# Layer 0 in plain fp32, its pair products on POOL, and layer 1's partial sums accumulated in ACT's product blocks

### What is the reference?

```python
# e: 1024 samples x 39 features x 16, gathered from 39 tables by ids
x0 = xk = e                                   # (b, f, d)
for W in (f0, f1, f2):                        # each layer has 128 outputs
    z = einsum('bfd,bgd->bfgd', x0, xk)       # reshaped to (b, f*g, d)
    cur = einsum('bpd,pm->bmd', z, W)
    outs.append(cur); xk = cur
z = sum(concatenate(outs, axis=1), axis=-1)   # 3 x 128 values a sample
h = concatenate([z, dense_ctx], axis=1)
h = maximum(h @ W_top1 + b_top1, 0); h = maximum(h @ W_top2 + b_top2, 0)
y = h @ W_top3
```

### What was edited?

Layer 0's weights and pair products stay plain fp32: one fp32 matmul a block in place of three fp32r ones, and no high and low halves. POOL makes the pair products, with a buffer for all 7 blocks, and no longer adds ACT's blocks. ACT now has 24 features and DVE 15. DVE adds each of its products in place onto one of ACT's 24 blocks of the same chunk, which leaves 24 blocks; four `tensor_reduce` instructions a chunk, each over 32 of the 128 columns, sum them through a view with the block index innermost. cur0's halves are double-buffered and made in one piece each.

```diff
-DVE_GROUPS = [0, 3, 5, 8]
+DVE_GROUPS = [2, 4, 7, 9]
 ACT_GROUPS = [j for j in range(GROUPS) if j not in DVE_GROUPS]
 DVE_F = sum(GROUP_F[j] for j in DVE_GROUPS)
 ACT_F = sum(GROUP_F[j] for j in ACT_GROUPS)
-ADDS = len(ACT_GROUPS) - 2
-LAST = len(ACT_GROUPS) - 1
-FOLDS = 5
+PARTS = ACT_F
+SUMS = 4
+SUM_M = M // SUMS
...
-DVE_PAIRS = [1, 3, 9, 13, 15, 22, 24]
-ACT_PAIRS_HI = [2, 6, 9, 15, 16, 24, 26]
-DVE_PAIRS_LO = [4, 6, 12, 15, 16, 25, 30]
-PE_W0 = [9, 12, 16, 21, 24, 30, 34]
-ACT_CUR0_LO, ACT_CUR0_HI = 33, 0
-DVE_CUR0_LO, DVE_CROSS0, DVE_CUR0_HI = 34, 37, 3
+PE_W0 = [9, 13, 17, 21, 25, 28, 31]
+ACT_CUR0 = 33
+DVE_CUR0, DVE_CROSS0 = 34, 37
...
-        w0_hi = sb("w0_hi", [P, BLOCKS, M], F32R)
-        w0_lo = sb("w0_lo", [P, BLOCKS, M], F32R)
+        w0_sb = sb("w0_sb", [P, BLOCKS, M])
...
-        pairs = sb("pairs", [P, PAIR_SLOTS, COLS])
-        pairs_hi = sb("pairs_hi", [P, SLOTS, COLS], F32R)
-        pairs_lo = sb("pairs_lo", [P, SLOTS, COLS], F32R)
-        cur0_hi = sb("cur0_hi", [P, COLS], F32R)
-        cur0_lo = sb("cur0_lo", [P, COLS], F32R)
+        pairs = sb("pairs", [P, BLOCKS, COLS])
+        cur0_hi = sb("cur0_hi", [P, 2, COLS], F32R)
+        cur0_lo = sb("cur0_lo", [P, 2, COLS], F32R)
...
-        acc = sb("acc", [P, 2, 2 * M])
-        fold = sb("fold", [P, 2, 2 * M])
...
+        parts = scaled[:, :, :, :].rearrange("p a g (k m) -> p a (g k) m", m=M)
...
-            def add_chunk(n, par):
-                for k in range(1, LAST):
-                    pool.wait_ge(s_scaled, n * ACT_F + taken(ACT_GROUPS, ACT_GROUPS[k]))
-                    if k > 1:
-                        pool.wait_ge(s_added, n * ADDS + k - 1)
-                    pool.tensor_tensor(scaled[:, par, 0, :], scaled[:, par, 0, :], scaled[:, par, k, :],
-                                       ALU.add).then_inc(s_added, 1)
+            def make_pairs(q, j):
+                if j == 0:
+                    pool.wait_ge(s_cur0, BLOCKS * q)
+                    pool.wait_ge(s_shift0, 16 * BLOCK_SHIFTS * (q + 1))
+                    pool.wait_ge(s_rep, 16 * BLOCK_SHIFTS * (q + 1))
+                if j == FIRST_HALF:
+                    pool.wait_ge(s_shift1, 16 * BLOCK_SHIFTS * (q + 1))
+                pool.tensor_tensor(pairs[:, j, :], x_shift[:, j, :], x_rep[:, :], ALU.mult).then_inc(s_pairs, 1)
...
+            def tile(t, more, last=False):
+                for i in range(TILE_QUADS):
+                    for j in range(BLOCKS):
+                        c = i * BLOCKS + j
+                        if c == GATHERED_AT and not last:
+                            pool.wait_ge(s_gathered, 16 * NF * (t + 2) - 16 * EARLY_F)
+                            pool.wait_ge(s_scratch, 16 * (t + 1))
+                        if c == GATHERED_AT + 1 and more:
+                            start_gathers(t + 2)
+                        if not (last and i == TILE_QUADS - 1):
+                            make_pairs(t * TILE_QUADS + i + 1, j)
+                        if last:
+                            continue
+                        if c < GATHERED_AT:
+                            for f in range(share[c + early], share[c + early + 1]):
+                                gather(f)
...
             def layer0(q, j, first):
-                pe.wait_ge(s_pairs_lo, BLOCKS * q + j + 1)
+                pe.wait_ge(s_pairs, BLOCKS * q + j + 1)
                 if j == 0 and not first:
-                    pe.wait_ge(s_cur0_lo, 2 * q)
-                hi, lo = pairs_hi[:, j % SLOTS, :], pairs_lo[:, j % SLOTS, :]
-                pe.matmul(cur0_ps[:, :], w0_hi[:, j, :], hi, start=(j == 0), stop=False)
-                pe.matmul(cur0_ps[:, :], w0_lo[:, j, :], hi, start=False, stop=False)
-                pe.matmul(cur0_ps[:, :], w0_hi[:, j, :], lo, start=False,
+                    pe.wait_ge(s_cross0, q)
+                pe.matmul(cur0_ps[:, :], w0_sb[:, j, :], pairs[:, j, :], start=(j == 0),
                           stop=(j == BLOCKS - 1)).then_inc(s_cur0, 1)
...
-            def group(q, pos, first):
+            def group(q, par, pos, first):
                 c, j = divmod(pos, GROUPS)
                 w = M * GROUP_F[j]
                 if not (first and pos < Y_BANKS):
                     bank_read(q, pos - Y_BANKS)
                 if pos == 0:
-                    pe.wait_ge(s_cur0_lo, 2 * q + 1)
-                if pos == 3 * GROUPS:
-                    pe.wait_ge(s_cur0_lo, 2 * q + 2)
+                    pe.wait_ge(s_cur0_lo, q + 1)
                 y = y_ps[:, pos % Y_BANKS, 0:w]
                 ws = slice(j * GF * M, j * GF * M + w)
                 xs = slice(c * P, (c + 1) * P)
-                pe.matmul(y, cur0_hi[:, xs], w1_hi[:, ws], start=True, stop=False)
-                pe.matmul(y, cur0_hi[:, xs], w1_lo[:, ws], start=False, stop=False)
-                pe.matmul(y, cur0_lo[:, xs], w1_hi[:, ws], start=False, stop=True).then_inc(s_y, 1)
...
-            def cur0_hi_part(q, hi):
-                cols = slice(LO, COLS) if hi else slice(0, LO)
-                if hi:
-                    act.wait_ge(s_cross0, q + 1)
-                else:
-                    act.wait_ge(s_cur0, BLOCKS * (q + 1))
-                act.activation(cur0_hi[:, cols], cur0_ps[:, cols], ACT.Copy).then_inc(s_cur0_hi, 1)
-            def pairs_hi_part(q, j, first):
-                act.wait_ge(s_pairs, BLOCKS * q + j + 1)
-                if not (first and j < SLOTS):
-                    act.wait_ge(s_cur0, BLOCKS * q + max(j - SLOTS + 1, 0))
-                act.activation(pairs_hi[:, j % SLOTS, :], pairs[:, j % PAIR_SLOTS, :], ACT.Copy).then_inc(s_pairs_hi, 1)
+            def cur0_hi_part(q, par):
+                act.wait_ge(s_cur0, BLOCKS * (q + 1))
+                act.activation(cur0_hi[:, par, :], cur0_ps[:, :], ACT.Copy).then_inc(s_cur0_hi, 1)
...
-                    act.wait_ge(s_fold, FOLDS * (n - 1))
+                    act.wait_ge(s_cur1, SUMS * (n - 1))
...
-                    if pos == ACT_CUR0_HI:
-                        cur0_hi_part(q, True)
-                    if not last:
-                        if pos in ACT_PAIRS_HI:
-                            pairs_hi_part(q + 1, ACT_PAIRS_HI.index(pos), False)
-                        if pos == ACT_CUR0_LO:
-                            cur0_hi_part(q + 1, False)
+                    if pos == ACT_CUR0 and not last:
+                        cur0_hi_part(q + 1, 1 - par)
...
-            def make_pairs(q, j, first):
+            def make_pairs(j):
                 if j == 0:
-                    dve.wait_ge(s_shift0, 16 * BLOCK_SHIFTS * (q + 1))
-                    dve.wait_ge(s_rep, 16 * BLOCK_SHIFTS * (q + 1))
+                    dve.wait_ge(s_shift0, 16 * BLOCK_SHIFTS)
+                    dve.wait_ge(s_rep, 16 * BLOCK_SHIFTS)
                 if j == FIRST_HALF:
-                    dve.wait_ge(s_shift1, 16 * BLOCK_SHIFTS * (q + 1))
-                if not (first and j < PAIR_SLOTS):
-                    dve.wait_ge(s_pairs_lo, BLOCKS * q + max(j - PAIR_SLOTS + 1, 0))
-                dve.tensor_tensor(pairs[:, j % PAIR_SLOTS, :], x_shift[:, j, :], x_rep[:, :],
-                                  ALU.mult).then_inc(s_pairs, 1)
-            def pairs_lo_part(q, j):
-                dve.wait_ge(s_pairs_hi, BLOCKS * q + j + 1)
-                dve.tensor_tensor(pairs_lo[:, j % SLOTS, :], pairs[:, j % PAIR_SLOTS, :],
-                                  pairs_hi[:, j % SLOTS, :].bitcast(F32), ALU.subtract).then_inc(s_pairs_lo, 1)
-            def cur0_lo_part(q, hi):
-                cols = slice(LO, COLS) if hi else slice(0, LO)
-                dve.wait_ge(s_cur0_hi, 2 * q + (2 if hi else 1))
-                dve.tensor_tensor(cur0_lo[:, cols], cur0_ps[:, cols], cur0_hi[:, cols].bitcast(F32),
+                    dve.wait_ge(s_shift1, 16 * BLOCK_SHIFTS)
+                dve.tensor_tensor(pairs[:, j, :], x_shift[:, j, :], x_rep[:, :], ALU.mult).then_inc(s_pairs, 1)
+            def cur0_lo_part(q, par):
+                dve.wait_ge(s_cur0_hi, q + 1)
+                dve.tensor_tensor(cur0_lo[:, par, :], cur0_ps[:, :], cur0_hi[:, par, :].bitcast(F32),
                                   ALU.subtract).then_inc(s_cur0_lo, 1)
             def sum_cross0(q):
                 dve.tensor_reduce(cross0T[:, bass.ds(q * QUAD_B, QUAD_B)],
                                   cur0_ps[:, :].rearrange("p (b d) -> p b d", d=D), AX.X, ALU.add).then_inc(s_cross0, 1)
-            def group(q, par, pos, first):
+            def group(q, par, pos):
                 c, j = divmod(pos, GROUPS)
-                if j == 0 and not (first and c < 2):
-                    dve.wait_ge(s_fold, FOLDS * (QUAD * q + c - 2) + 1)
+                i = DVE_GROUPS.index(j)
+                dve.wait_ge(s_scaled, q * (QUAD * ACT_F) + c * ACT_F + GF * (i + 1))
                 dve.wait_ge(s_y, POSITIONS * q + pos + 1)
-                for k in range(GF):
+                for k in range(GROUP_F[j]):
                     f = GF * j + k
```

(160 more changed lines are left out.)

### What does the profiler show before the change?

The page is one execution under the profiler, slowest core; times in us unless marked ns, Lnnn a source line. Parts: engine busy times, 40 slices in busy tenths (PEclk is TensorE's granted clock), DMA queues, the critical chain, the costliest instruction groups (busy, mean ns, idle before and its releaser), DMA issues.

```text
span 1543.1 us, 28079 instructions
## 1 busy us (share of the span) xinstructions
PE 1309.8 (85%) x5496; PEld 990.4 (64%) x5496; DVE 1372.0 (89%) x3243; ACT 1021.0 (66%) x3398; POOL 1075.7 (70%) x837
## 2 busy tenths in 40 slices
PE   0078888899888889989898898889898988989989
PEld 0056666677666667667676676667676666667765
DVE  3179999999999999999999989899999999999950
ACT  2047777767766777767676766767676767777761
POOL 7487777976777768976788767877678765454540
PEclk9989999999999999999999999999999999999999
DMA  7341242223221242222312242121422241212010
GB/s 180 70 84 32 55 78 55 57 57 57 53 57 31 56 76 56 57 46 40 71 43 54 54 78 57 38 49 33 76 55 58 56 68 39 54 30 54 3 35 1
DMA packets 155734, 85.00 MB, mean 55 GB/s; under 512 B 112578, under 2 KB 122050, under 8 KB 155572
## 3 DMA queue, kind: packets, MB, share of 16 engines
q1 hardware_dynamic: 134084, 73.27, 23.0%
q10 hardware_dynamic: 11504, 7.71, 1.9%
q0 software_dynamic: 9984, 2.58, 1.6%
HBM read 77.00 MB, written 6.49 MB: 54 GB/s over the span
## 4 chain that ended last, share of the span: by engine, by line
DVE 41%; issue 23%; PE 23%; POOL 6%; DVEq 3%; ACT 2%; DMA 1%; ACTq 0%; SPq 0%; POOLq 0%
DVE acc L798 13%; DVE pairs L763 6%; DVE pairs_lo L769 6%; PE y_ps L498 5%; PE y_ps L500 4%; PE y_ps L499 4%; POOL gathered_x L380 4%; DVE fold L812 4%; DVE cur L822 2%; DVE fold L817 2%; DVE fold L815 2%; DVE acc L794 2%; ACT scaled L633 2%; PE gram_ps L475 2%; DVEq L797 2%
## 5 line engine op out<-in xcount | busy, mean ns | idle before, releaser
L396 POOL TENSOR_TENSOR scaled<-scaled 128x512 f32<-128x512 f32 x512 | 715.2, 1397 | 313.1 <-ACT scaled L633 289.8
L633 ACT ACTIVATE scaled<-y_ps,x_sb 128x128 f32<-128x128 f32 x2944 | 809.8, 397 | 155.4 <-DVE cur L822 148.8
L498 PE MATMUL y_ps<-w_hi,cur_hi 128*128 128x512 f32 (+1 forms) x1280 | 577.2, 451 | 127.4 <-DVE acc L798 115.4
L798 DVE SCALAR_TENSOR_TENSOR acc<-y_ps,x_sb,acc 128x128 f32<-128x128 f32 x1792 | 504.9, 339 | 6.3 <-PE y_ps L500 6.2
L500 PE MATMUL y_ps<-w_hi,cur_lo 128*128 128x512 f32 (+1 forms) x1280 | 505.2, 395 | 0.0
L499 PE MATMUL y_ps<-w_lo,cur_hi 128*128 128x512 f32 (+1 forms) x1280 | 504.2, 394 | 0.0
L380 POOL DMA_INDIRECT gathered_x<-in_tbl,ids_sb x312 | 348.8, 1118 | 101.4 <-issue 72.7
L498 PEld LDWEIGHTS y_ps<-w_hi,cur_hi 128*128 128x128 f32 x1280 | 246.0, 192 | 248.3 <-DVE acc L798 164.2
L615 ACT ACTIVATE pairs_hi<-pairs 128x512 fp32r<-128x512 f32 x224 | 148.1, 661 | 245.3 <-DVE pairs L763 245.3
L500 PEld LDWEIGHTS y_ps<-w_hi,cur_lo 128*128 128x128 f32 x1280 | 245.8, 192 | 53.0
L499 PEld LDWEIGHTS y_ps<-w_lo,cur_hi 128*128 128x128 f32 x1280 | 247.5, 193 | 43.3 <-issue 1.4
(11 more groups left out here) (61 smaller groups left out, 705.1 us busy)
## 6 DMA issues: line engine op xcount, KB each, us to landing
x_shift<-x_by_feature SPq DMA_DIRECT2D x96, 312.0 KB
x_shift<-x_by_feature SPq DMA_DIRECT2D x96, 234.0 KB
x_rep<-x_by_feature SPq DMA_DIRECT2D x96, 78.0 KB
gathered_x<-in_tbl,ids_sb POOLq DMA_INDIRECT x312, 6.0
x_diag<-x_by_column SPq DMA_DIRECT2D x256, 10.0 KB
x_by_column<-permuted_x SPq DMA_DIRECT2D x8, 320.0 KB, 3.0
x_sb<-x_by_column SPq DMA_DIRECT2D x32, 80.0 KB
x_by_feature<-gathered_x SPq DMA_DIRECT2D x7, 312.0 KB, 5.4
```

Of the source, the lines that this page charges most:

```text
L396: pool.tensor_tensor(scaled[:, par, 0, :], scaled[:, par, 0, :], scaled[:, par, k, :], ALU.add).then_inc(s_added, 1)
L498: pe.matmul(y, cur0_hi[:, xs], w1_hi[:, ws], start=True, stop=False)
L633: act.activation(scaled[:, c % 2, ACT_GROUPS.index(j), k * M:(k + 1) * M], y_ps[:, pos % Y_BANKS, k * M:(k + 1) * M], ACT.Copy, scale=x_sb ...
L798: dve.scalar_tensor_tensor(out=a, in0=y, scalar=x, in1=a, op0=ALU.mult, op1=ALU.add).then_inc(s_acc, 1)
```

### How long did it take before?

| | before |
|---|---|
| median of 3 runs | 1548.52 us (1546.69 to 1549.87) |
| span of the profiled execution | 1543.1 us |
| PE busy | 1309.8 us (85%) |
| DVE busy | 1372.0 us (89%) |
| ACT busy | 1021.0 us (66%) |
| POOL busy | 1075.7 us (70%) |
| first 70 us | PE busy 1.91 us, POOL 44.87 us |
| last 43 us | PE busy 40.81 us, DVE 0 |

### What was predicted before the run?

DVE was to set the pace at 38.7 us a quad, with PE nearly equal at 38, taken together as 39.5 in place of 45 us. Over 32 quads that saves 176 us, so 1548.5 becomes 1372 us, range 1325 to 1470.

### Faster or slower?

Change in run time: +5.3%.

The changed kernel took 1634.72 us (median of 4 runs, 1633.46 to 1635.71) beside 1549.19 us: a ratio of 1.0534, 95% interval 1.0515 to 1.0553. It is 85.5 us slower where 176 us less were forecast.

A forecast was written before the change was run, and what follows sets the result against it.

The forecast's parts named there:

- 0.93 us each: DVE's 16 strided reductions a quad, 768 elements each, scaled from a contiguous 512-element one of 0.68 us; 14.9 us a quad.
- its rival: DVE's reads of stride 512 bytes run at half speed: reductions 1.6 us, quad about 50 us, time 1710 us; slower 0.19.
- the 800 ns of ACT's gram copy: Sign for slow strided access: ACT's copy with strided writes takes 800 ns for 320 elements, DVE's 512 contiguous ones 0.68 us.
- falls well clear: POOL trades 16 adds of 1.4 us for 7 products of that price, so it is no limit.
- A wait on ACT once a chunk: DVE waits for ACT's first four products each chunk, some 1.4 us, 5.6 us a quad.
- PE's layer 0 in plain fp32: 7 plain fp32 products replace 21 fp32r ones on PE: 0.9 us each for 512 columns, 6.3 us in place of 4.8.
- the prediction's sum: 32 quads, each going from 45 to 39.5 us, save 176 us, so 1548.5 becomes 1372 us.
- PE's 38 us: PE's quad: layer 1 27 us, layer 0 6.3 us, gram and layer 2 4.6 us; nearly DVE's loop.
- DVE's 38.7 us: DVE's loop a quad: 33 us of work plus 5.6 us of waits for ACT.
- the 0.8 us added for two nearly equal limits: DVE's 38.7 us and PE's 38 us rub through five banks, so a quad was taken as 39.5 us.

### Why was the prediction wrong?

**The outcome.** The kernel is 85.5 us slower, 1634.72 us against 1549.19, for two reasons that were taken away one by one. The main one is the strided read of the 512 reductions: each takes 1503 ns for 768 elements, where the same instruction over contiguous elements took 942 ns, and with contiguous reads alone the kernel took 1432.96 us, 202 us less. The second is a wait of POOL for the next tile's ids, put ahead of pair products that PE needs: six times PE stood still for 8.7 us or a little more, and with that wait moved behind the products the kernel took 1576.04 us, 59 us less. About 6 us of these 59 are another thing that the same constant moves: five gathers fewer ahead of POOL's first pair product, for which PE waited 0.50 us in place of 6.86. With both gone it took 1357.51 us, 12.5% under the kernel before. The kernels with contiguous reads sum the wrong elements, so this prices the stride; no run shows a kernel with the right sums at that time.

**The reductions: the term that was mis-sized.** The prediction took 0.93 us each, scaled from a contiguous reduction of 512 elements that took 0.68 us, and that is right for contiguous elements (942 ns). The elements here are 512 bytes apart. The prediction named this as its rival, and took as a sign of it the 800 ns of ACT's gram copy, whose writes are strided (no run tests whether the stride is what that copy costs), but it put only 0.19 on a slower kernel. The stride put DVE's loop at 45.0 us a quad where 38.7 us were forecast, and before the change a quad averaged 44.1 us, so all that DVE gained by giving up pairs, halves and folds was spent again. The Trainium skill bears on this: "Advanced Engine Details and Errata", section "SBUF Cachelines", says that SBUF is read in lines of 16 bytes and that at least two hits on a line are needed to absorb the memory's access latency. The runs agree: with every second fp32 element (two in 16 bytes) a reduction took 943 ns, with every fourth (one in 16 bytes) 1523 ns, about what 512 bytes cost (1506 ns). The penalty here was 0.56 to 0.58 us on 768 elements.

**The rival's price was too high.** For reductions of 1.6 us the prediction gave 50 us a quad, and 1710 us in all. Measured was 45.0 us with 1.50 us. The durations of a timeline overlap: from one start to the next a reduction takes 1.41 us (859.36 to 860.77 us) and four accumulations 1.04 us, not 1.50 and 1.12. By such spacings the sum is 16 x 1.41 + 60 x 0.26 + 4 x 1.3 + 1.3 = 44.7 us, within 1% of the quad.

**POOL: the missing term.** The prediction said that POOL, with less work, "falls well clear". Busy time said so too, and POOL was indeed busy only 251 of 600 us. But in the trace its instructions are executed in order, and the change put the pair products, which PE needs within a few positions, on the queue that also waits for the ids. Before, that queue held adds which DVE folds later, and of their waits for the ids only one, of 5.0 us, shows between 400 and 1400 us; in PE's own list no wait was for POOL. The prediction looked at POOL's work and not at its waits. In one tile POOL is ready for the ids at 744.40 us, the end of its copy of x; SP issues them at 770.73 us, 26.3 us later, and the fourth product starts at 773.90 us, where PE had wanted it since 766.5 us.

**What was right.** A wait on ACT once a chunk of 1.4 us was forecast, and 1.30 us were measured. PE's layer 0 in plain fp32 was put at 0.9 us for 512 columns; where a gram matmul follows, that starts 0.86 us after it (711.96 to 712.82 us in the kernel with both causes taken away). That kernel is the one the prediction's sum describes, and it took 38.1 us a quad and 1357.51 us in all where 39.5 and 1372 were forecast. PE's 38 us was right: PE was busy 592 of 600 us, 37.6 us a quad. DVE's 38.7 us was about 2 us too high even without the stride, because it was added up from durations that overlap: busy 490 of 600 us, DVE worked 31 us a quad and not 33, and with four waits of 1.3 us that makes some 36 us, an estimate. So PE was the only limit, and the 0.8 us added for two nearly equal limits that get in each other's way wasn't needed. The change's idea, DVE's work down and PE next, came out in that kernel; the data layout and one wait undid it in the changed one.

### What carries over to other kernels?

Before a sum over blocks is written as a view with the block index innermost, look at how far apart consecutive elements lie: at 16 and at 512 bytes an fp32 reduction on DVE ran at 1.5 us for 768 elements in place of 0.94, and without this the kernel was 202 us faster, 13% of the 1549 us before the change. When work that the busiest engines need is moved to a queue with time to spare, read that queue's waits and not its busy time: everything behind a wait inherits it. And size a loop from start to start, not by the durations of its rows.

### What did the runs show of the hardware?

- An fp32 `tensor_reduce` of 768 elements on DVE out of SBUF takes 942 ns contiguous, 943 ns at a stride of 8 bytes, 1523 ns at 16 bytes and 1506 ns at 512 bytes: a step between 8 and 16 bytes, and no further cost at 512. Strides between 8 and 16 bytes were not run.
- When PE stands still for a late pair product, its granted clock falls from the 2.4 GHz level to the 1.2 GHz one and stays there for a time after PE works again. PE's last matmul before the wait starts at 766.15 us and the next at 775.22 us. The granted clock is 1.00 between 766 and 769 us and 0.50 between 770 and 779 us, and the layer-1 matmuls right after the wait are 0.43 us apart in place of 0.23. With both causes gone and PE busy throughout it is 1.00 between 400 and 1000 us. What this adds to each wait was not measured on its own.

```profile
766.00:769.00 3.00, 0.54 (x4) 0.30 (x2) 2.96 (x5) 0.01 (x1) 0.00 (x0) 1.00 0.70 83
770.00:779.00 9.00, 3.79 (x7) 2.38 (x8) 0.39 (x2) 1.16 (x5) 4.75 (x5) 0.50 0.73 107
```
